# Moving the readers of the broadcast decay rows to the end of each engine's step

## The diff under test

Three statements move within each engine's step; nothing is added or left out. On VectorE the decay arguments of the next pair go from ahead of `out_low` to behind the halo copies. On ScalarE the `e_cum` exponential goes behind the last high-part split, and the exponential of the decay arguments behind the gate's tanh. On GpSimd `decayed_c` (c times `e_cum`) goes from behind the second low-part split to behind the sums of y.

```diff
@@ GpSimd step
                 split_low(m, 1)
-                if nxt is not None:
-                    decayed_c(nxt)
...
                     nc.gpsimd.tensor_tensor(yy_sum[:], yy_sum[:], y_sq[i][:], ALU.add).then_inc(ystats_done, 1)
+                    decayed_c(nxt)
@@ ScalarE step
                     c_columns(nxt)
-                    j = nxt % 2
-                    act.wait_ge(cum_loaded[j], cum_loads(nxt))
-                    since(act, cdec_ready, nxt - 1)
-                    since(act, state_step, 4 * (nxt - 1))
-                    nc.scalar.activation(e_cum[j][:], cum_h[j][:], ACT.Exp, scale=-1.0).then_inc(ecum_ready, 1)
-                    decay(nxt)
...
                     split_high(m, 3)
+                    j = nxt % 2
+                    act.wait_ge(cum_loaded[j], cum_loads(nxt))
+                    since(act, cdec_ready, nxt - 1)
+                    since(act, state_step, 4 * (nxt - 1))
+                    nc.scalar.activation(e_cum[j][:], cum_h[j][:], ACT.Exp, scale=-1.0).then_inc(ecum_ready, 1)
                     gate_tanh(nxt)
+                    decay(nxt)
@@ VectorE step
                     beta_sum(nxt)
-                    dve.wait_ge(cum_loaded[nxt % 2], cum_loads(nxt))
-                    decay_args(nxt, lambda a, part: cum_b[nxt % 2][:, a, part])
                     out_low(nxt)
...
                     halo_by_token(nxt)
+                    dve.wait_ge(cum_loaded[nxt % 2], cum_loads(nxt))
+                    decay_args(nxt, lambda a, part: cum_b[nxt % 2][:, a, part])
                     gate_product(nxt)
```

## The program it belongs to

```python
zxbca = x @ W_in.T
x_t, z_t, b_t, c_t, a_log = jnp.split(zxbca, [...], axis=-1)
decay = jnp.exp(-jnp.exp(a_log))
def step(states, inp):
    xt, bt, ct, dec = inp
    states = states * dec[:, :, None, None] + xt[..., None] * bt[:, :, None, :]
    yt = jnp.einsum('bhpn,bhn->bhp', states, ct) + xt * D
    return (states, yt)
...
y = y * jax.nn.silu(z_t)          # then layer norm over 2048 with gamma, beta
return y @ W_out.T
```

## The kernel as it stood

| | |
|---|---|
| time, median of 3 runs | 296.64 us (295.1 to 296.85) |
| the profiled execution's own time | 294.65 us |
| its span, slowest core | 292.8 us (cores 282.2 to 292.8) |
| TensorE matmul busy | 272.6 us, 93% |
| VectorE busy | 221.8 us, 76% |
| GpSimd busy | 168.7 us, 58% |
| ScalarE busy | 144.3 us, 49% |
| the chain that ended last | TensorE 77%, VectorE 8%, DMA 7% |

### Its profile

One profiled execution on the slowest core, in us unless ns is written; L12 is line 12 of the kernel. 1 busy time (PEld: TensorE's weight loads), 2 busy tenths in 40 slices (PEclk: granted clock), 3 DMA queues, 4 the chain that ended last, 5 costly groups with the idle time before them and its releaser, 6 DMA issues.

```text
span 292.8 us, 6233 instructions; the slowest of 8 cores (282.2 to 292.8 us)
## 1 busy us (share of the span) xinstructions
PE 272.6 (93%) x2097; PEld 249.9 (85%) x2097; DVE 221.8 (76%) x450; ACT 144.3 (49%) x316; POOL 168.7 (58%) x156
## 2 busy tenths in 40 slices
PE   7899992999999999999999999999999869999990
PEld 7899982988989989989989989989887769988870
DVE  5408474697899899899989989989996975685643
ACT  4404451645655645646455554456463157676520
POOL 6005372757687686696686696485788425435130
PEclk9855798699999999999999999999999799999997
DMA  5990039694744776645756636637314102554002
GB/s 160 241 331 38 5 52 357 162 320 137 200 148 123 178 256 179 181 94 194 163 173 255 201 81 215 172 136 185 98 63 143 64 12 72 168 191 144 0 3 79
DMA packets 17268, 43.73 MB, mean 149 GB/s; under 512 B 2320, under 2 KB 8528, under 8 KB 14800
## 3 DMA queue, kind: packets, MB, share of 16 engines
q1 hardware_dynamic: 17232, 43.28, 49.5%
HBM read 42.71 MB, written 0.56 MB: 148 GB/s over the span
## 4 chain that ended last, share of the span: by engine, by line
PE 77%; DVE 8%; DMA 7%; issue 3%; SPq 1%; ACT 1%; DVEq 0%; ACTq 0%
PE bank L1161 16%; PE bank L1162 14%; PE bank L1163 14%; DMA w_raw<-w_blocks_dram 5%; PE bank L1176 3%; PE bank L1320 3%; PE bank L1512 2%; PE bank L1386 2%; PE bank L1387 2%; PE bank L1393 2%; PE bank L1507 2%; PE bank L1509 2%; PE bank L1340 2%; PE bank L1357 2%; DMA xin<-x_dram 2%
## 5 line engine op out<-in xcount | busy, mean ns | idle before, releaser
L467 POOL TENSOR_TENSOR w_lo<-w_raw,w_hi 128x512 fp32r<-128x512 f32 x84 | 119.0, 1430 | 37.3 <-ACT w_hi L551 32.8
L1161 PE MATMUL bank<-hT_hi,w_hi 128*128 128x256 f32 x312 | 93.1, 299 | 5.5 <-ACT bT L612 5.5
L1162 PE MATMUL bank<-hT_lo,w_hi 128*128 128x256 f32 x312 | 88.8, 284 | 0.0
L1163 PE MATMUL bank<-hT_hi,w_lo 128*128 128x256 f32 x312 | 88.7, 284 | 0.0
L1161 PEld LDWEIGHTS bank<-hT_hi,w_hi 128*128 128x128 f32 x312 | 60.2, 193 | 10.7 <-ACT bT L612 5.7
L551 ACT CAST w_hi<-w_raw 128x512 fp32r<-128x512 f32 x96 | 58.3, 619 | 10.6 <-DMA w_raw<-w_blocks_dram 9.3
L1162 PEld LDWEIGHTS bank<-hT_lo,w_hi 128*128 128x128 f32 x312 | 60.1, 193 | 0.6
L1163 PEld LDWEIGHTS bank<-hT_hi,w_lo 128*128 128x128 f32 x312 | 60.1, 192 | 0.0
L483 POOL TENSOR_TENSOR c_dec<-cT,e_cum 128x256 f32<-128x256 f32 x16 | 12.8, 802 | 41.0 <-ACT cT L625 39.5
L1013 DVE TENSOR_TENSOR y_lo<-y_raw,y_hi 128x256 fp32r<-128x256 f32 x16 | 20.5, 1280 | 8.7 <-ACT y_hi L687 8.7
L823 DVE TENSOR_TENSOR w_lo<-w_raw,w_hi 128x512 fp32r<-128x512 f32 x12 | 14.4, 1204 | 8.2 <-ACT w_hi L551 8.2
(11 more groups left out here) (187 smaller groups left out, 585.2 us busy)
## 6 DMA issues: line engine op xcount, KB each, us to landing
w_raw<-w_blocks_dram SPq DMA_DIRECT2D x15, 1024.0 KB, 6.6
w_raw<-w_blocks_dram SPq DMA_DIRECT2D x16, 512.0 KB, 4.2
o_raw<-w_out_dram SPq DMA_DIRECT2D x16, 256.0 KB, 5.9
w_mod_sb<-w_mod_dram SPq DMA_DIRECT2D x4, 1024.0 KB, 10.8
cum_b<-cum_rows_scratch SPq DMA_DIRECT2D x30, 128.0 KB, 6.3
w_mod_sb<-w_mod_dram SPq DMA_DIRECT2D x8, 256.0 KB, 8.4
cum_h<-cum_rows_scratch SPq DMA_DIRECT2D x30, 64.2 KB, 7.0
w_raw<-w_blocks_dram SPq DMA_DIRECT2D x4, 256.0 KB, 9.5
```

Source lines behind the costliest of these rows:

```text
L467: nc.gpsimd.tensor_tensor(w_lo[m % 2][:, part], w_raw[m % 2][:, part], w_hi[m % 2][:, part].bitcast(F32), ALU.subtract).then_inc(wlo_pool, 1)
L1161: nc.tensor.matmul(bank, lhsT=hi_l, rhs=hi_r, start=start, stop=False)
L1162: nc.tensor.matmul(bank, lhsT=hi_l, rhs=lo_r, start=False, stop=False)
L1163: return nc.tensor.matmul(bank, lhsT=lo_l, rhs=hi_r, start=False, stop=stop)
```

## Expected

The prediction took TensorE to bound the pair loop at 11.19 us per step; 15 steps times zero, with 0.5 us either way at the last transition, summed to 296.6 us; it predicted 296.4 us, range 294.4 to 298.6 us.

## Measured

Run time went up by 3.4%.

The changed kernel takes 303.68 us (303.47 to 304.0) against 295.87 us (294.0 to 296.85) for the kernel before on the same chip: 1.0337 times as long, 95% interval 1.0291 to 1.0384. The forecast of no change missed; it is slower by 3.4%. Ratios and their intervals leave out executions in which the cores of one die ran long at a lower clock, while the medians are over all executions, so a ratio is not the quotient of two medians (here that would be 1.026).

The account below looks back on a forecast made before the run.

Parts of the forecast that it names:

- The forecast of no change: Whole kernel: 296.4 us predicted, range 294.4 to 298.6 us, with chance 0.80 of staying within 1%.
- TensorE sets the pace in the loop: Steady pair loop: products of x with the decays begin 11.19 us apart, with the chain between them along TensorE.
- VectorE's queue holds the same work: VectorE's step: late arguments end near 148.2, Exp near 148.9, mixing wants them at 150.01; 15 steps times zero.
- GpSimd's 2.79 us of idle time: GpSimd's step: idle time ahead of c times e_cum goes to a low-part split, with no cost on TensorE's path.
- The way to the other side: Pair loop: moved GpSimd split lengthens VectorE's work, mixing late, 0.3 us in each of 15 steps, 301 us; slower chance 0.11.
- The last pair transition: End of the pair loop, VectorE in the chain: arguments only swap places within a busy queue, 0.5 us either way.

## Looking back

### Why the prediction was wrong

**The main cause.** After the change VectorE's decay arguments (both tensor inputs in SBUF) run beside GpSimd's product and fourth split, and the low part of the output weights runs beside the third split. While a GpSimd operation that started first runs, such a VectorE operation stands still. Four arguments grew from 1.12 to 2.64 us and `o_lo` from 0.74 to 1.86 us; VectorE was busy for 11.40 us of a step instead of 10.03 and became the engine that sets the pace: 12.08 us per step instead of 11.19, for as long as its queue also held the modulation sums. Two kernels show it: with the changed order kept but GpSimd's fourth split cut to 8 of 512 columns, the time was 292.53 us (0.995 of before); with the complete changed kernel and one more wait, which holds that split until the arguments are made, it was 293.57 us (0.998 of before), against 1.034 for the change alone.

**TensorE sets the pace in the loop.** True of the kernel before: steps 11.19 us apart along TensorE, VectorE idle for 1.16 us of each (11.19 less 10.03 busy). The room was thin: 0.53 us of it is VectorE's wait for the high part of y, which every step keeps. And it was measured with the overlaps that the old order happened to have.

**VectorE's queue holds the same work, so the late arguments end in time, about 1.1 us ahead of the mixing, and each of 15 steps costs nothing.** This is the step that failed. The list of instructions was the same, their lengths were not: VectorE's step grew by 1.4 us, more than its 1.16 us of room. Over ten and nine steps in the middle of the loop, VectorE's groups in the two kernels are these (count, busy us, mean ns). Before:

```profile
L1013 DVE TENSOR_TENSOR y_lo<-y_raw,y_hi 128x256 fp32r<-128x256 f32 x9 | 12.3, 1372 | 4.8 <-ACT y_hi L687 4.8
L935 DVE SCALAR_TENSOR_TENSOR wb_sum<-o_raw,col,wb_sum 128x512 f32<-128x512 f32 x10 | 11.9, 1194 | 0.3
L944 DVE SCALAR_TENSOR_TENSOR dec<-cum_b,cum_s,causal 128x128 f32<-128x128 f32 x40 | 11.3, 340 | 0.0
L931 DVE SCALAR_TENSOR_TENSOR wg_sum<-o_raw,col,wg_sum 128x512 f32<-128x512 f32 x10 | 10.8, 1076 | 0.0
L807 DVE SCALAR_TENSOR_TENSOR e_hT<-w_mod_sb,cc,e_hT 128x512 f32<-128x512 f32 x8 | 9.3, 1161 | 0.0
L967 DVE TENSOR_TENSOR dec<-dec,bank 128x256 f32<-128x256 f32 x20 | 7.5, 417 | 0.9 <-PE bank L1320 0.9
L916 DVE SCALAR_TENSOR_TENSOR o_lo<-o_raw,col,o_hi 128x512 fp32r<-128x512 f32 x10 | 7.4, 738 | 0.0
```

After:

```profile
L943 DVE SCALAR_TENSOR_TENSOR dec<-cum_b,cum_s,causal 128x128 f32<-128x128 f32 x36 | 23.7, 717 | 0.0
L915 DVE SCALAR_TENSOR_TENSOR o_lo<-o_raw,col,o_hi 128x512 fp32r<-128x512 f32 x9 | 16.5, 1837 | 0.0
L930 DVE SCALAR_TENSOR_TENSOR wg_sum<-o_raw,col,wg_sum 128x512 f32<-128x512 f32 x9 | 12.9, 1430 | 0.0
L934 DVE SCALAR_TENSOR_TENSOR wb_sum<-o_raw,col,wb_sum 128x512 f32<-128x512 f32 x9 | 8.8, 980 | 0.3
L966 DVE TENSOR_TENSOR dec<-dec,bank 128x256 f32<-128x256 f32 x20 | 7.4, 408 | 0.0
L806 DVE SCALAR_TENSOR_TENSOR e_hT<-w_mod_sb,cc,e_hT 128x512 f32<-128x512 f32 x8 | 5.9, 741 | 0.0
L1010 DVE TENSOR_TENSOR y_lo<-y_raw,y_hi 128x256 fp32r<-128x256 f32 x9 | 5.1, 572 | 4.8 <-ACT y_hi L680 4.8
```

Per step the arguments gained 4 x 377 ns, `o_lo` 1099 and `wg_sum` 354; `y_lo` gave back 800, `wb_sum` 214, the modulation sum `e_hT` 420, and, from the same two views, the gating of y 104 (529 to 425): 2.96 less 1.54, 1.42 us more. The busy time of one step says 1.37. The mixing of the decays, with one input in PSUM, kept its length (417 and 408 ns).

Before, the collisions were also paid by GpSimd, whose split took 1480 ns, product 823 and sum of y 905. After, they took 1415, 638 and 738; only its sum of the squares of y grew, from 774 to 860. The likely reading is that the new order let GpSimd come first more often, and VectorE, with less room, stood waiting.

On this the Trainium skill, page "SBUF — State Buffer", section "Who interferes with whom", says that a VectorE instruction with two SBUF inputs contends with a GpSimd instruction that reads SBUF, that one with at most one SBUF input outside the 2-port modes doesn't, and that whoever issues first blocks the other for the whole instruction. This trace agrees: the same low part of y took 0.42 us when it started 0.01 us ahead of GpSimd's split and 1.51 us when it started 0.07 us behind, and the mixing from PSUM never grew.

**GpSimd's 2.79 us of idle time can take a split for nothing.** Wrong. That idle time was when VectorE ran the arguments and `o_lo` unheld. With only the `e_cum` Exp and the product moved, the third split went into it and the arguments, in their old place, took 2.16 us; the kernel took 296.05 us against 294.05.

**The way to the other side.** The prediction did name it, a split beside VectorE's work that delays the mixing, with 0.3 us in each of 15 steps, 301 us and a chance of 0.11. The mechanism was right, its size wrong: 8.1 us in the first ten steps and 2.8 us in two later ones, less 1.9 us by which the steady loop began sooner. The timeline of the kernel before had the size: y's low part at 0.42 and at 1.51 us beside the same split. The mean lengths over a loop hide that an operation has two lengths, and asking why would have made this the likely case.

**The last pair transition moves by 0.5 us either way.** Held on VectorE alone: from one mixing of the decays to the next the last step took 11.48 us (215.59 to 227.07 us) where it took 11.19 before (206.81 to 218.00 us). TensorE's product behind the mixing, which the time follows, missed it: 11.19 us after the product before (216.68 to 227.87 us) where it was 10.21 (208.60 to 218.81 us), 1.0 us more. With GpSimd's fourth split cut short it was 10.21 us again, and with the added wait 10.72, so the swap of places without the full hold did stay within 0.5 us.

### What to carry to other kernels

Before moving an operation of VectorE or GpSimd, list for both what runs beside it, by where the inputs lie. An operation with two SBUF inputs fits beside a GpSimd gap, one that reads PSUM fits beside GpSimd's work, and GpSimd's idle time is not free while VectorE depends on it. When an instruction's group mean is well over its shortest case, look for what stood beside it, and price the move with the longest case. A wait that keeps the two apart can be worth more than a full queue: here 0.75 us of waiting per step gave back about 10 us.

### What was not expected of the hardware

- Putting the product and the `e_cum` Exp back made the changed kernel slower still, 312.35 us: four short operations, 340 ns each when free, took 3.75 us beside four GpSimd operations in a row and ended 0.14 us behind the last of them (145.68 against 145.54 us). As these rows read, a run of short operations is held again at each GpSimd operation that starts ahead of one of them.
- On one core of the control kernel (GpSimd's fourth split cut in the order of before) VectorE waited 2.3 us in two waits for the broadcast decay rows, and the step with the longer wait, 2.0 us, took 13.84 us instead of 11.19; on two cores of the kernel before the same wait came to 1.5 and 2.0 us. On no core of the changed kernel did VectorE wait for them. Late rows do happen, and the late readers miss them, but that is far less than the 9 us lost.
